# Window attention block: the per-head masking of k moves from VectorE to ScalarE

### What is the reference?

```python
hw = windows(layernorm(x, norm1_g, norm1_b))            # (1024 windows, 64 tokens, 48)
qkv = (hw @ qkv_w + qkv_b).reshape(Bw, N, 3, HEADS, HD)
q, k, v = qkv[:, :, 0], qkv[:, :, 1], qkv[:, :, 2]      # each (Bw, heads, N, HD)
attn = jnp.einsum('bhnd,bhmd->bhnm', q * SCALE, k)
attn = softmax(attn + rel_bias[None], axis=-1)
out = jnp.einsum('bhnm,bhmd->bhnd', attn, v)            # heads joined again to 48 channels
x = x + unwindows(out @ proj_w + proj_b)
h2 = layernorm(x, norm2_g, norm2_b)
return x + gelu(h2 @ fc1_w + fc1_b) @ fc2_w + fc2_b
```

### What was edited?

ScalarE makes the three masked copies of k: `mask_k` becomes three activations (Copy, with the mask column as the scale of each partition). In ScalarE's order they stand behind the exponential of the pair two before (three of four) or behind the probability copies (pair p+1 of a batch). The function is dropped from VectorE. `qk_t` and `k_blocks` get another order of their axes, with the pair outside of b and e, so that each activation reads and writes a tile of one pair; the copies that fill `qk_t` and the score products follow that order.

```diff
@@
-        qk_t = sb("qk_t", [128, 2, 2, 2, UNITS, TOK])
-        k_blocks = sb("k_blocks", [128, 2, 2, UNITS, HEADS, TOK])
+        qk_t = sb("qk_t", [128, 2, 2, 2, 2, 2 * TOK])
+        k_blocks = sb("k_blocks", [128, 2, 2, 2, 2, HEADS, TOK])
@@ scores, TensorE
-                                           qk_t[rows, part, b, 0, u, :],
-                                           k_blocks[rows, part, b, u, :, :].rearrange("p h t -> p (h t)"),
+                                           qk_t[rows, part, 0, pair, b, TOK * e:TOK * e + TOK],
+                                           k_blocks[rows, part, pair, b, e, :, :].rearrange("p h t -> p (h t)"),
@@ ScalarE
-                act.activation(qk_t[:, part % 2, :, :, :, :].rearrange("p b m u t -> p b (m u t)"), pair_ps[:, :, :],
-                               ACT.Copy).then_inc(qk_ok, 1)
+                act.activation(qk_t[:, part % 2, :, :, :, :].rearrange("p m r b t -> p b (m r) t"),
+                               pair_ps[:, :, :].rearrange("p b (mr t) -> p b mr t", t=2 * TOK), ACT.Copy).then_inc(qk_ok, 1)
+
+            def mask_k(p, ready, count):
+                part, pair = divmod(p % PAIRS, 2)
+
+                wait(act, ready, count)
+                for h in range(HEADS):
+                    ins = act.activation(k_blocks[:, part, pair, :, :, h, :].rearrange("p b e t -> p (b e) t"),
+                                         qk_t[:, part, 1, pair, :, :].rearrange("p b (e t) -> p b (e t)", e=2),
+                                         ACT.Copy, scale=k_mask[:, h:h + 1])
+                ins.then_inc(k_ok, 1)
@@ ScalarE's order
+            mask_k(0, first_qk_ok, 1)
             act.wait_ge(qk_mm, 1)
...

+            mask_k(1, qk_ok, 1)
@@
                     exp(p - 1)
                     probs_t_out(p - 1, 0)
                     probs_t_out(p - 1, 1)
+                if not first:
+                    mask_k(p + 1, qk_ok, 2 * n + 1)
                 qk_out(2 * n + 1)
 
                 exp(p)
+                mask_k(p + 2, qk_ok, 2 * n + 2)
                 v_out(2 * n)
                 probs_t_out(p, 0)
                 probs_t_out(p, 1)
@@
                 exp(p + 1)
+                mask_k(p + 3, qk_ok, 2 * n + 2)
                 v_out(2 * n + 1)
@@
                 exp(p + 2)
                 if not last:
                     qk_out(2 * n + 2)
+                    mask_k(p + 4, qk_ok, 2 * n + 3)
                 probs_t_out(p + 2, 0)
                 probs_t_out(p + 2, 1)
@@ VectorE
-            def mask_k(p, ready, count):
-                part, pair = divmod(p % PAIRS, 2)
-                units = slice(2 * pair, 2 * pair + 2)
-
-                wait(dve, ready, count)
-                for h in range(HEADS):
-                    ins = dve.tensor_scalar(k_blocks[:, part, :, units, h, :], qk_t[:, part, :, 1, units, :],
-                                            k_mask[:, h:h + 1], None, ALU.mult)
-                ins.then_inc(k_ok, 1)
@@ VectorE's order
-            mask_k(0, first_qk_ok, 1)
@@
                 top(p)
-                mask_k(p + 1, qk_ok, 2 * n + 1)
@@
                 top(p + 1)
-                mask_k(p + 2, qk_ok, 2 * n + 2)
                 job_stats(n, 0)
 
                 normalise(p)
                 top(p + 2)
-                mask_k(p + 3, qk_ok, 2 * n + 2)
                 job_stats(n, 1)
@@
                 top(p + 3)
-                if not last:
-                    mask_k(p + 4, qk_ok, 2 * n + 3)
-                else:
+                if last:
                     tokens2_rest(0, 0)
```

More of the change, by code:

```diff
@@ L534, in scores @@
                 for e in range(2):
-                    u = 2 * pair + e
                     at = HEADS * TOK * e
@@ L795, in qk_out @@
                 wait(act, qk_mm, part + 1)
-                act.activation(qk_t[:, part % 2, :, :, :, :].rearrange("p b m u t -> p b (m u t)"), pair_ps[:, :, :],
-                               ACT.Copy).then_inc(qk_ok, 1)
+                act.activation(qk_t[:, part % 2, :, :, :, :].rearrange("p m r b t -> p b (m r) t"),
[5 more added lines that the diff above has]
+                    ins = act.activation(k_blocks[:, part, pair, :, :, h, :].rearrange("p b e t -> p (b e) t"),
+                                         qk_t[:, part, 1, pair, :, :].rearrange("p b (e t) -> p (b e) t", e=2),
+                                         ACT.Copy, scale=k_mask[:, h:h + 1])
+                ins.then_inc(k_ok, 1)
             def v_out(part):
@@ L863, in _ @@
             act.wait_ge(first_qk_mm, 1)
-            act.activation(qk_t[:, 0, :, :, 0:2, :].rearrange("p b m u t -> p b m (u t)"),
+            act.activation(qk_t[:, 0, :, 0, :, :].rearrange("p m b t -> p b m t"),
                            qk_of(probs_t_ps)[:, :, :, 0:2 * TOK], ACT.Copy).then_inc(first_qk_ok, 1)
+            mask_k(0, first_qk_ok, 1)
             act.wait_ge(qk_mm, 1)
-            act.activation(qk_t[:, 0, :, :, 2:UNITS, :].rearrange("p b m u t -> p b m (u t)"),
+            act.activation(qk_t[:, 0, :, 1, :, :].rearrange("p m b t -> p b m t"),
                            qk_of(pair_ps)[:, :, :, 2 * TOK:UNITS * TOK], ACT.Copy).then_inc(qk_ok, 1)
+            mask_k(1, qk_ok, 1)
             act.wait_ge(small_step, 8)
```

### Where does the old version spend its time?

The page is one execution under the profiler, slowest core; times in us unless marked ns, Lnnn a source line. Parts: engine busy times, 40 slices in busy tenths (PEclk is TensorE's granted clock), DMA queues, the critical chain, the costliest instruction groups (busy, mean ns, idle before and its releaser), DMA issues.

```text
span 155.2 us, 4137 instructions; the slowest of 8 cores (147.6 to 155.2 us)
## 1 busy us (share of the span) xinstructions
PE 118.6 (76%) x1682; PEld 93.7 (60%) x1682; DVE 118.4 (76%) x301; ACT 80.9 (52%) x145; POOL 83.7 (54%) x128
## 2 busy tenths in 40 slices
PE   6565965972996974976694996589939979959992
PEld 3144644852685853765673685469737958848881
DVE  5884599999879999989998989996350399726541
ACT  3136274372088544467552386823297358838840
POOL 5347064357586259675369474379886222990000
PEclk9965598699699999999998799955685899999999
DMA  5899000000000000000000000000000001310113
GB/s 118 191 343 334 19 0 0 0 4 0 0 6 0 6 0 0 4 0 6 0 0 4 0 4 0 4 0 0 0 0 4 0 15 42 101 51 4 51 55 101
DMA packets 3346, 5.70 MB, mean 37 GB/s; under 512 B 256, under 2 KB 2688, under 8 KB 3200
## 3 DMA queue, kind: packets, MB, share of 16 engines
q1 hardware_dynamic: 3328, 5.45, 11.7%
HBM read 3.88 MB, written 1.57 MB: 35 GB/s over the span
## 4 chain that ended last, share of the span: by engine, by line
DVE 49%; PE 33%; issue 7%; ACT 4%; POOL 3%; DMA 2%; SPq 0%; DVEq 0%; POOLq 0%; ACTq 0%
DVE k_blocks L1032 21%; DVE biased L1041 8%; PE scores_ps L540 6%; DVE row_top L1046 6%; DVE stats L945 5%; PE probs_t_ps L617 4%; PE scores_ps L608 3%; PE probs_t_ps L554 3%; DVE tokens_both L1070 3%; PE pair_ps L516 2%; PE pair_ps L592 2%; DMA x_in<-x_front 2%; PE scores_ps L602 2%; PE mixed_ps L570 2%; PE single_ps L585 2%
## 5 line engine op out<-in xcount | busy, mean ns | idle before, releaser
L461 POOL TENSOR_TENSOR lowered<-biased,row_top 128x768 f32<-128x768 f32 x16 | 24.1, 1507 | 29.3 <-DVE row_top L1046 29.3
L1032 DVE TENSOR_SCALAR k_blocks<-qk_t,first_weights 128x256 f32<-128x256 f32 x48 | 36.8, 820 | 2.4 <-ACT qk_t L864 2.4
L540 PE MATMUL scores_ps<-k_blocks,qk_t 64*64 64x192 f32 x256 | 16.1, 373 | 22.1 <-DVE k_blocks L1032 22.1
L790 ACT ACTIVATE probs_t<-probs_t_ps 128x384 f32<-128x384 f32 x32 | 14.2, 489 | 27.0 <-PE probs_t_ps L554 26.6
L540 PEld LDWEIGHTS scores_ps<-k_blocks,qk_t 64*64 64x64 f32 x256 | 9.1, 145 | 24.8 <-DVE k_blocks L1032 24.1
L816 ACT ACTIVATE probs<-lowered 128x768 f32<-128x768 f32 x16 | 13.5, 845 | 13.3 <-POOL lowered L461 13.3
L395 POOL TENSOR_TENSOR rstd<-small,minus_half 128x8 f32<-128x8 f32 x12 | 20.0, 1675 | 0.0
L1070 DVE TENSOR_TENSOR tokens_both<-pair_ps,tokens_both 64x512 fp32r<-64x512 f32 x16 | 11.0, 689 | 10.2 <-ACT tokens_both L826 10.0
L1041 DVE TENSOR_TENSOR biased<-scores_ps,other_weights 128x768 f32<-128x768 f32 x16 | 15.3, 954 | 4.2 <-PE scores_ps L540 4.2
L1046 DVE TENSOR_REDUCE row_top<-biased 128x12 f32<-128x768 f32 x16 | 15.3, 954 | 0.6
L554 PE MATMUL probs_t_ps<-first_weights,probs 128*128 128x128 f32 x96 | 15.4, 302 | 0.0
(11 more groups left out here) (101 smaller groups left out, 216.4 us busy)
## 6 DMA issues: line engine op xcount, KB each, us to landing
x<-x_back SPq DMA_DIRECT2D x1, 1536.0 KB, 12.1
out<-x SPq DMA_DIRECT2D x8, 192.0 KB, 2.0
x_in<-x_front SPq DMA_DIRECT2D x3, 384.0 KB, 8.2
other_weights<-other SPq DMA_DIRECT2D x1, 472.0 KB, 7.4
x_in<-x_front SPq DMA_DIRECT2D x2, 192.0 KB, 2.9
first_weights<-first SPq DMA_DIRECT2D x1, 241.5 KB, 5.2
```

Source lines behind the costliest of these rows:

```text
L461: pool.tensor_tensor(lowered[:, p % 2, :, :], biased[:, p % 2, :, :], broadcast(row_top[:, p % 2, :], 2, TOK), ALU.subtract).then_inc(lowe ...
L540: mm = pe.matmul(scores_ps[TOK * b:TOK * b + TOK, a, at:at + HEADS * TOK], qk_t[rows, part, b, 0, u, :], k_blocks[rows, part, b, u, :, :]. ...
L790: act.activation(turned_probs_out(e), turned_probs(e), ACT.Copy).then_inc(probs_t_ok, 1)
L1032: ins = dve.tensor_scalar(k_blocks[:, part, :, units, h, :], qk_t[:, part, :, 1, units, :], k_mask[:, h:h + 1], None, ALU.mult)
```

### How long did it take before?

| | |
|---|---|
| time, median of 3 runs | 157.14 us (155.09 to 157.79) |
| time of the profiled execution | 156.99 us |
| its span on the slowest core | 155.2 us |
| spans of the eight cores | 147.6 to 155.2 us |
| VectorE busy | 118.4 us, 76% |
| TensorE matmuls busy | 118.6 us, 76% |
| GpSimd busy | 83.7 us, 54% |
| ScalarE busy | 80.9 us, 52% |
| chain that ended last | VectorE 49%, TensorE 33%, issue 7%, ScalarE 4% |

### Faster or slower?

Faster: a run takes 10.1% less time than it did.

The changed kernel took 140.99 us (139.32 to 142.55, 4 runs) against 157.46 us (155.09 to 157.93) for the kernel before in the same session; the ratio is 0.8995, 95% interval 0.879 to 0.920.

What follows compares the result with a forecast made beforehand. VectorE was taken to bound the attention loop; without the masks a batch falls from 22.2 to about 19.8 us, four batches give 4 x 2.3 = 9 us, the tail stays: 157.1 - 9.1 = 148.0 us, between 142.5 and 154.0.

Steps and rivals of the forecast that it cites:

- VectorE as the bound, masks as its largest item: Attention loop: VectorE busy 21.34 of 22.17 us a batch, 9.5 of it in 12 masks of 850 ns.
- A steady batch of 19.8 us: Attention loop: a batch of four pairs would take about 19.8 us instead of 22.2.
- a chain of one pair through bias, maximum and GpSimd's subtraction (18 us a batch): Scores to mix, about 7 us for two pairs; with copies and masks ahead, the worse interleaved chain takes some 18.
- one to two us for stalls and throttled stretches: Added to the 18 us batch for in-order stalls of three engines above 16 us and throttled stretches.
- What a mask costs ScalarE, 370 to 430 ns: One 256-element mask on ScalarE, estimated from its copies and exponentials; 4.4 to 5.2 us a batch.
- The sum for a batch, 16.8 to 17.6 us: ScalarE's work in a loop batch once it makes the masks, beside TensorE's 16.36 us.
- Four times the gain of one batch, 9 us: Attention loop: four batches, each 2.3 us shorter, give 9 us.
- The tail keeps its length: The MLP tail after about 105 us was to stay as long as before, gaining nothing.
- Slower if a mask cost ScalarE 850 ns, 161 us: Strided masks cost ScalarE VectorE's 850 ns: 22.6 us a batch, kernel about 161; chance 0.08 of slower by over 2%.
- The allowance for stalls, 0.7 us a batch: In the slow case, stalls lengthen a batch from ScalarE's 22.6 us of work to 23.3.

### Why was the prediction wrong: right direction, gain too small by nearly half?

The main cause of the measured 16.5 us is that the masks no longer stand in VectorE's fixed order. VectorE's busy time in a steady batch fell from 21.34 to 12.51 us, and TensorE's wait for the masks, over the kernel, from 22.1 to 2.3 us. Between the profiled executions, the loop from the first to the last score products fell from 85.1 to 72.8 us, 12.3 of the 17.7 us of span; 4.9 us more came from the tail behind the last score products, where TensorE kept nearly its full clock, and 0.5 from the lead. The forecast had 9.1 us, all of it in the loop.

- **VectorE as the bound, masks as its largest item: held.** In a steady batch VectorE was busy 21.34 of 22.17 us; in the changed kernel it is 12.51 of 19.75. With the same copies made on VectorE again, into a spare tile that nobody reads, the kernel took 150.2 us, and the loop grew by 6.1 of the 11.4 us that it had lost (means of eight cores: 84.8 before, 73.4 changed). By the whole kernel's ratios, the spare copies took back 9.9 of 15.8 us. What stayed gained is the dependency: TensorE's score products no longer wait for masks that stand behind other steps in VectorE's order. The new order of axes alone gave 157.1 us, nothing.

- **A steady batch of 19.8 us: the number held, its working only in part.** The two steady batches measured 19.74 and 19.75 us. The forecast had added them up from a chain of one pair through bias, maximum and GpSimd's subtraction (18 us a batch) and one to two us for stalls and throttled stretches. Both batches ran at granted clock 1.00, so nothing in them was throttled. The chain that ended last in the second of them has no bias, maximum or subtraction in it: of its 19.75 us, ScalarE has 12.1, TensorE 6.4 and issue 1.3, and the masks are now its largest item. ScalarE's order in turn with TensorE's sets the batch, though ScalarE is busy only 16.79 of 19.75 us. That the forecast's sum came to 19.8 all the same was in part luck.

- **What a mask costs ScalarE, 370 to 430 ns: too low.** It took 503 ns (492 to 515), though three in a row occupy only 1.30 us. The sum for a batch, 16.8 to 17.6 us, was still met (17.48 and 16.79), because successive activations overlap. The 844 and 489 ns rows from which the estimate came have no scale given per partition. The Trainium skill's "ScalarE: Activation LUTs", under "What ACT_TABLE_LOAD costs", has 186 ns + 0.833 ns an element, about 93 ns for each per-partition operand, and an overlap of about 93 ns; an estimate from that page is 186 + 213 + 93 = 492 ns. The trace agrees, with 492 ns as its shortest.

- **Four times the gain of one batch, 9 us: the first failed step.** The batch of 22.17 us from which the gain was taken was the shortest of the three whole batches before; the others took 23.69 and 22.77, and the first had granted clock 0.85. The first batch fell by 4.6 us to 19.09 on the slowest core, and by 3.7 us on the mean of eight, where 2.3 had been allowed for (and 22.17 less the forecast 19.8 is 2.4). There the score products of the second pair had waited for masks that VectorE made only after bias and maximum of the first; they now start 4.28 us after those of the first pair instead of 5.73. With the spare copies made on VectorE, the first batch still took only 20.0 us (mean; 23.4 before, 19.6 changed), so most of its gain goes with this dependency, though some of VectorE's work had only slipped into later batches. The loop gave 12.3 us, not 9.1.

- **The tail keeps its length: the second failed step.** On the slowest core it took 54.75 us at clock 0.84 before and 49.83 us at 0.97 after, with the same products on TensorE. "0.84" is a mean over stretches at 1.2 and at 2.4 GHz: on that core the clock was at 1.2 GHz (0.50) from 101.2 us for 10.2 us, just behind a wait of 1.73 us for the last masks, and again (0.51) from 114.8 us for 6.9 us, from within a wait of 2.52 us for `heads`, another of VectorE's results. On another core of the same execution the first of these stretches lasted 3.4 us, the second did not come, and the tail took 49.2 us. The prediction took the throttled stretches for a cost that stays, and did not ask why the clock fell. Before, TensorE stood idle for masks 14 times in 16 pairs. With four products of zeros put ahead of each pair's score products in the kernel before, the loop was unchanged at 84.7 us, no tail was longer than 50.5 us, and the kernel took 153.7 us, 1.5% less (0.9% to 2.2%). So the clock's part of the gain, about 2.4 us by that ratio and 4.3 in the tail of a slowest core, is a consequence of the same waits. The Trainium skill's "TensorE: Matmul & The Clock Gate", in Part 1, says that "the default state is throttled, and activity releases the throttle"; the run with four products agrees where the first batch went from clock 0.85 to 1.00, and not in the second, which stayed at 0.93.

- **Slower if a mask cost ScalarE 850 ns, 161 us: right side, too mild.** With every mask made twice on ScalarE, 21.66 us of its work a batch, the batch became 24.5 us on one core and 27.3 us on the slowest, and the kernel took 168.1 us. The allowance for stalls, 0.7 us a batch, was too small: ScalarE stands in the chain of every pair, so 5 us more of its work made a batch 4.8 to 7.5 us longer while ScalarE still had idle time, and the granted clock was lower too (0.93 and 0.88).

What stays open: how much of the gain is VectorE's time and how much the dependency lies between two readings, 6.1 of 11.4 us by the loop and 9.9 of 15.8 by the whole kernel. The run with spare copies can't settle it, as its tail (52.6 us, mean) ran at a lower clock than the changed kernel's and also held VectorE work that had slipped out of the loop.

### What carries over to other kernels?

Work moved off the engine with a full order pays twice when another engine waits for it: once for the time, once because its result no longer queues behind unrelated steps; size the two apart, and batch by batch, the first one too. Ask of every throttled stretch what TensorE waited for ahead of it: a change that closes those waits can give the clock back in stages that it does not touch. The engine that takes the work has room only up to its place in the chain: with ScalarE busy for 85 to 89% of a batch the kernel still gained, and 5 us more a batch cost 4.8 to 7.5.

### What did the runs show of the hardware?

VectorE's mask has no single cost of 820 ns. Of the kernel before, the whole line, and then the same line in the stretch from 64.5 to 66.8 us; after them, the stretch's GpSimd subtraction from the timeline:

```profile
L1032 DVE TENSOR_SCALAR k_blocks<-qk_t,first_weights x48: 340/405/1590, 13.4 to 100.1; 128x256 f32<-128x256 f32 x48
```

```profile
L1032 DVE TENSOR_SCALAR k_blocks<-qk_t,first_weights x3: 342/346/1562, 64.6 to 66.4; 128x256 f32<-128x256 f32 x3
```

```profile
64.81 1.51 POOL L461 TENSOR_TENSOR lowered<-biased,row_top 128x768 f32<-128x768 f32 x1 [1.50 <-DVE row_top L1046]
```

The figures are shortest, median and longest in ns. Two masks took 342 and 346 ns; the one issued at 64.9 us, while GpSimd's subtraction ran until 66.32, took 1562 ns and ended just behind it. The other masks of this core fall in the same two kinds. 25 of the 48 began within one of GpSimd's tensor-tensor instructions of the subtraction or of a norm; they took 404 to 1590 ns, and each ended 146 to 151 ns behind that instruction. The other 23 took 340 to 348 ns, among them some that ran within GpSimd's small power instructions (128x8). At 342 ns each, 48 masks would be 16.4 us; they took 36.8, so some 20 us of VectorE's time went into masks held up, by this reading, by GpSimd's work on SBUF. On ScalarE the same masks lie between 492 and 515 ns whatever GpSimd does:

```profile
L804 ACT ACTIVATE k_blocks<-qk_t,first_weights x48: 492/505/515, 13.5 to 84.7; 128x256 f32<-128x256 f32 x48
```

The Trainium skill's "GPSIMD Engine Reference", under "Specifications", lists GpSimd's SBUF interfaces as shared with VectorE, with contention for VectorE instructions in a 2-port mode or with two SBUF inputs. The trace agrees in that the masks were held, 1562 ns against 342, by their timing alone. Which mode the masks ran in is not shown, and no run here took GpSimd's work away.
